# New places for the scan stage's pieces, and a new order of the C, W_v, W_qk, W_o and W_down transfers

### What does this kernel compute?

```
xz = x @ W_in;  xc, r = split(xz)
xs = causal_conv(xc, conv_w, 4 taps, full 256x256 per tap) + conv_b
u  = silu(xs);  dbc = u @ W_x
delta = softplus(dbc[:, :128] @ W_dt + b_dt);  Bm, Cm = the 16 + 16 columns that follow
h[l, d, n] = exp(delta * A) * h[l-1, d, n] + delta * u * Bm      (scan over 512 tokens, n = 16)
y[l, d] = sum_n h[l, d, n] * Cm[l, n] + u * D
x1 = layernorm(x + (y * silu(r)) @ W_out + xs)
score = x1 @ w_router;  the 64 best tokens of each batch, 256 in all, are gathered
attention of 16 heads (8 key and value heads) over the 256 chosen tokens, rope, W_o; gated feed-forward
the gated result replaces the chosen rows;  out = layernorm(x1 + that)
```

### What was edited?

All eight tables and LAST_TAIL get new contents. On PE, cv1c of a batch moves from the first step to the end of step 14 of the batch before, where ga now stands too; cv0a, cv0b and cv0c stand together at the end of step 10; bc moves from step 6 to step 8, r0 from step 1 to step 3, cs from a fourth batch's first step to the third batch's last. ACT, DVE and POOL follow; on POOL s5 and s6 move up by one product each, on DVE the ranks end one step sooner. In the fourth batch hs moves from step 5 to 3, hp from 6 to 5, ht from 8 to 9. On SP the C transfers 29 and 30 move ahead of W_v, and W_o and W_down move behind W_q and W_k. No instruction is added or removed.

```diff
--- before.py
+++ after.py
@@ -32,78 +32,72 @@
 
 
 PE_MID = {
-    0: (('cs', -2),),
-    1: (('r0', 1),),
-    6: (('bc', 1),),
-    8: (('xT1', 2),),
-    9: (('cr', 1),),
-    10: (('cv0a', 2), ('cv0b', 2), ('sb', -1)),
-    12: (('cv0c', 2), ('cv0d', 2)),
-    14: (('cv1a', 2), ('pf', -1)),
-    15: (('ga', -1),),
+    4: (('dl0', 1),),
+    7: (('xT0', 2),),
+    8: (('bc', 1), ('xT1', 2)),
+    14: (('pf', -1),),
+    15: (('cs', -1),),
 }
 PE_END = {
-    0: (('cv1c', 1),),
-    2: (('cv1d', 1),),
-    3: (('r1', 1),),
-    4: (('dl0', 1), ('dl1', 1)),
+    0: (('cv1d', 1),),
+    3: (('r0', 1), ('r1', 1)),
+    4: (('dl1', 1),),
     5: (('o0', -1), ('o1', -1)),
-    6: (('xT0', 2),),
-    13: (('du0', 1), ('du1', 1)),
-    14: (('cv1b', 2),),
+    9: (('cr', 1),),
+    10: (('cv0a', 2), ('cv0b', 2), ('cv0c', 2), ('sb', -1)),
+    12: (('cv0d', 2),),
+    13: (('du0', 1), ('cv1a', 2), ('du1', 1)),
+    14: (('cv1b', 2), ('ga', -1), ('cv1c', 2)),
 }
 ACT_MID = {
-    4: (('cv1d', 1),),
-    6: (('o0', -1),),
-    7: (('bc', 1),),
-    9: (('xT1', 2),),
-    13: (('cv0d', 2), ('du0', 1)),
+    1: (('cs', -2),),
+    3: (('cv1d', 1),),
+    5: (('dl0', 1),),
+    10: (('cr', 1),),
+    13: (('du0', 1),),
+    14: (('du1', 1),),
 }
 ACT_HEAD = {
     4: (('su', 1),),
-    5: (('dl0', 1),),
-    7: (('s1', 1), ('xT0', 2)),
-    9: (('s2', 1),),
-    10: (('la1', -1),),
+    6: (('o0', -1),),
+    9: (('bc', 1), ('s2', 1), ('xT1', 2)),
 }
 ACT_REST = {
-    0: (('cs', -2),),
     5: (('dl1', 1),),
-    6: (('o1', -1),),
-    9: (('cr', 1), ('la0', -1)),
+    7: (('o1', -1), ('s1', 1), ('xT0', 2)),
+    9: (('la0', -1),),
+    10: (('la1', -1),),
     11: (('s3', 1),),
-    13: (('du1', 1),),
-    15: (('ga', -1),),
+    12: (('cv0d', 2),),
+    14: (('ga', -1),),
 }
 DVE_MID = {
-    3: (('y1', -1),),
-    7: (('ls1', -1),),
-    11: (('k0', -1), ('s4', 1), ('k1', -1)),
-    12: (('k2', -1),),
-    13: (('k3', -1),),
-    14: (('pf', -1),),
+    2: (('y0', -1),),
+    12: (('k1', -1),),
 }
 DVE_AT = {
-    1: (('y0', -1),),
+    2: (('y1', -1),),
     6: (('ls0', -1),),
+    7: (('ls1', -1),),
     10: (('s3', 1),),
-    11: (('s5', 1),),
-    12: (('s6', 1),),
+    11: (('s4', 1), ('s5', 1), ('k0', -1)),
+    12: (('k2', -1), ('k3', -1), ('s6', 1)),
+    14: (('pf', -1),),
 }
 POOL_HEAD = {
     8: (('lp0', -1),),
-    12: (('s5', 1),),
+    12: (('s6', 1),),
 }
 POOL_MID = {
-    3: (('g0', -1), ('g1', -1)),
     7: (('rs', 1),),
-    12: (('s6', 1),),
+    11: (('s5', 1),),
 }
 POOL_AT = {
+    2: (('g0', -1), ('g1', -1)),
     8: (('lp1', -1),),
 }
-LAST_TAIL = ('y0', 'y1', 'g0', 'g1', 'q0', 'q1', 'o0', 'q2', 'q3', 'ls0', 'o1', 'lp0', 'ls1', 'q4', 'lp1', 'q5', 'q6', 'la0', 'la1', 'sb', 'q7', 'k0', 'q8', 'k1', 'k2', 'k3', 'v0', 'q9', 'q10', 'pf', 'q11', 'ga', 'v1', 'cs')
-NORM_AT = {5: 'hs', 6: 'hp', 7: 'hr', 8: 'ht'}
+LAST_TAIL = ('y0', 'y1', 'g0', 'g1', 'q0', 'q1', 'q2', 'o0', 'q3', 'ls0', 'o1', 'lp0', 'ls1', 'lp1', 'q4', 'la0', 'q5', 'q6', 'la1', 'sb', 'k0', 'q7', 'k1', 'q8', 'k2', 'v0', 'k3', 'q9', 'q10', 'q11', 'pf', 'v1', 'ga', 'cs')
+NORM_AT = {3: 'hs', 5: 'hp', 7: 'hr', 9: 'ht'}
 FIRST_LATE = {0: ("cv1b",), 1: ("cv1c",), 2: ("cv1d",), 3: ("r0", "r1")}
 FIRST_LATE_ACT = {3: ("cv1d",)}
 LATE = ("cv1b", "cv1c", "cv1d", "r0", "r1")
@@ -557,7 +551,7 @@
             for g in range(1, NCW):
                 widen_c(g)
             load_x(2)
-            for g in range(NCW, B * NPAIR - 3):
+            for g in range(NCW, B * NPAIR - 1):
                 if g % NPAIR == 0:
                     widen_delta(g // NPAIR)
                 if g == NPAIR:
@@ -572,14 +566,12 @@
             sp.wait_ge(du_ready, KD * B)
             sp.wait_ge(res_ready, B)
             load("w_v", w_v, wv.rearrange("(k p) n -> p k n", p=P))
-            widen_c(B * NPAIR - 3)
-            load("w_o", w_o, wo.rearrange("(h p) n -> p h n", p=P))
-            widen_c(B * NPAIR - 2)
-            load("w_dn", w_dn, w_down.rearrange("(f p) n -> p f n", p=P))
             widen_c(B * NPAIR - 1)
             wait_drained(sp, ("o1", B - 2))
             load("w_qk", w_qk[:, :, 0:N_HEADS * HEAD_DIM], wq.rearrange("(k p) n -> p k n", p=P))
             load("w_qk", w_qk[:, :, N_HEADS * HEAD_DIM:], wk.rearrange("(k p) n -> p k n", p=P))
+            load("w_o", w_o, wo.rearrange("(h p) n -> p h n", p=P))
+            load("w_dn", w_dn, w_down.rearrange("(f p) n -> p f n", p=P))
             sp.wait_ge(scanned, NU)
             sp.wait_ge(weighed, B * NST)
             load("w_gu", w_gu[:, :, 0:FF], w_gate.rearrange("(k p) n -> p k n", p=P))
```

### Where does the old version spend its time?

How to read it: one execution, slowest core, us unless ns; L and a number is a source line. 1 busy time by engine, 2 the same in 40 slices (tenths; PEclk the granted TensorE clock), 3 DMA queues, 4 the chain that set the end, 5 groups by cost and what they waited for, 6 DMA issues and landing times.

```text
span 438.6 us, 6333 instructions
## 1 busy us (share of the span) xinstructions
PE 389.4 (89%) x2015; PEld 241.1 (55%) x2015; DVE 283.3 (65%) x523; ACT 284.5 (65%) x610; POOL 278.5 (64%) x268
## 2 busy tenths in 40 slices
PE   5897899979999999999887989794878996999994
PEld 3443454535545545545444546351665785888893
DVE  0502699679675889775889799992367394553442
ACT  4337589995978997688994897960353563544320
POOL 3001057886898899888898999994453266544112
PEclk9999999989999999999986999988888998999998
DMA  7200521105111104111004125657500000112000
GB/s 228 80 4 7 127 89 50 47 27 115 67 51 49 38 26 104 41 50 50 28 27 102 43 83 170 153 181 223 205 0 1 1 2 0 50 66 79 2 0 24
DMA packets 18324, 29.51 MB, mean 67 GB/s; under 512 B 1754, under 2 KB 10292, under 8 KB 18036
## 3 DMA queue, kind: packets, MB, share of 16 engines
q1 hardware_dynamic: 18196, 28.85, 21.8%
q0 software_dynamic: 96, 0.26, 0.2%
HBM read 22.30 MB, written 2.62 MB: 57 GB/s over the span
## 4 chain that ended last, share of the span: by engine, by line
PE 60%; ACT 17%; DVE 7%; issue 7%; POOL 7%; DMA 1%; SPq 1%; ACTq 0%; DVEq 0%; POOLq 0%
PE bank L613 12%; PE bank L597 11%; PE bank L737 8%; ACT loop_buf L1092 7%; ACT front_a L1102 4%; PE bank L764 3%; PE bank L924 3%; PE bank L659 3%; PE bank L635 3%; POOL state L1612 3%; PE bank L900 2%; PE bank L807 2%; PE bank L699 2%; PE bank L932 2%; PE bank L677 2%
## 5 line engine op out<-in xcount | busy, mean ns | idle before, releaser
L1243 DVE TENSOR_TENSOR_SCAN state<-front_a,bank 128x512 f32<-128x512 f32 x88 | 103.5, 1206 | 22.4 <-PE bank L597 19.3
L597 PEld LDWEIGHTS bank<-ident,loop_buf 128*128 128x128 f32 x512 | 60.8, 147 | 66.9 <-issue 28.7
L597 PE MATMUL bank<-ident,loop_buf 128*128 128x128 f32 x512 | 82.3, 290 | 15.0 <-ACT loop_buf L1092 13.5
L1102 ACT ACTIVATE front_a<-loop_buf,a_neg 128x512 f32<-128x512 f32 x128 | 86.2, 713 | 10.1 <-DVE state L1243 8.4
L1092 ACT ACTIVATE loop_buf<-copy,b_rows 128x256 f32<-128x256 f32 x190 | 79.0, 496 | 0.1
L613 PE MATMUL bank<-front_c,conv_raw 128*128 128x512 f32 x128 | 59.1, 599 | 2.2 <-ACT front_c L959 1.8
L1612 POOL TENSOR_TENSOR state<-state,c_own 128x1024 f32<-128x1024 f32 x22 | 52.7, 2399 | 10.7 <-DMA c_own<-c_stage 6.2
L1612 POOL TENSOR_TENSOR state<-state,front_a 128x1024 f32<-128x1024 f32 x22 | 53.8, 2450 | 8.6 <-DVE state L1243 8.4
L737 PE MATMUL bank<-state,fold 128*64 128x512 f32 x176 | 52.5, 673 | 6.8 <-POOL state L1612 6.8
L1243 DVE TENSOR_TENSOR_SCAN copy<-front_a,bank 128x512 f32<-128x512 f32 x40 | 47.0, 1205 | 8.6 <-PE bank L597 6.7
L1625 POOL TENSOR_TENSOR loop_buf<-copy,b_rows 128x512 f32<-128x512 f32 x31 | 34.4, 1111 | 23.8 <-ACT copy L959 19.9
(11 more groups left out here) (219 smaller groups left out, 677.9 us busy)
## 6 DMA issues: line engine op xcount, KB each, us to landing
front_a<-c_stage SPq DMA_DIRECT2D x16, 256.0 KB
loop_buf<-front_b SPq DMA_DIRECT2D x32, 128.0 KB, 2.4
c_own<-c_stage SPq DMA_DIRECT2D x16, 256.0 KB
copy<-in_L_attn_x SPq DMA_DIRECT2D x4, 512.0 KB, 5.5
front_b<-in_L_ffn_wo SPq DMA_DIRECT2D x1, 2048.0 KB, 19.8
copy<-in_L_ffn_wq SPq DMA_DIRECT2D x1, 2048.0 KB, 15.4
out<-x SPq DMA_DIRECT2D x4, 512.0 KB, 3.0
conv_raw<-in_L_attn_conv_w SPq DMA_DIRECT2D x2, 512.0 KB, 3.8
```

Of the source, the lines that this page charges most:

```text
L597: return pe.transpose(dst, src, ident[:])
L1102: act.activation(decay[:, u % NDA, :], delta_wide[:, b % 2, k, :], ACT.Exp, scale=a_neg[:, k, m:m + 1]).then_inc(decay_made, 1)
L1243: dve.tensor_tensor_scan(state[t % NH][:, j, :], decay[:, u % NDA, :], bank[BU_BANK[u % NBU]][:], 0.0, ALU.mult, ALU.add).then_inc(scanned, 1)
```

### How long did it take before?

| | |
|---|---|
| runs of the kernel before | 439.43, 444.21, 440.61 us; median 440.61 |
| profiled execution | 440.3 us, of which the span from the first to the last instruction is 438.6 us |
| mean granted clock of PE | 0.958 of full speed |
| busy share of the span | PE 89%, DVE 65%, ACT 65%, POOL 64% |
| scans (first to last) | 54.4 to 299.1 us; the batches start at 54.4, 116.3, 181.3 and 247.1 us |

### What was predicted before the run?

PE's work bounds it to 217 us, then POOL's products and their waits, with C and W_k late at the end. Savings of 1.6 + 6.2 + 0.8 + 0.9 + 1.8 = 11.3 from 440.3 give 429.0 us, range 423.5 to 436.0.

### Did it help?

Change in run time: -3.0%.

The changed kernel takes 431.21 us (median of 10 runs, 424.8 to 434.56), the kernel before, run beside it, 441.16 (10 runs, 439.14 to 444.33): ratio 0.970, 95% interval 0.964 to 0.976. This ratio rests on the faster runs alone; the two medians give 0.977. The forecast was 429.0, range 423.5 to 436.0. The profiled execution of the changed kernel took 422.4 us (span 420.7), less than any of these ten runs; what it was spared is the subject of half of the experiments.

A forecast was written before the change was run, and what follows sets the result against it.

The forecast's parts named there:

- (a): New places of the pieces in the scan stage: 1.6 us saved, between 5.0 saved and 6.8 lost.
- POOL's new wait for the logarithm: POOL's s5, moved up one product, would wait 2.5 us for ACT's logarithm, offsetting 2.4 us of waits lost.
- (b): C transfers ahead of W_o and W_down: POOL's 6.2 us wait goes, and the last state sum gains 0.8.
- (c): W_q and W_k issued earlier on SP's queue: q0 directly follows PE's last state sum, 0.9 us saved.
- the first rival: End of the scans: W_k takes C's place as the late transfer, only the tail's 1.8 us remains, 438.5 us; chance 0.06.
- (d): New order of the tail, with k0 and the second norm row sooner: 1.8 us saved.
- an end that the forecast had named and not taken: Tail: the gather, 3.57 us at half clock, might fall into a full-clock stretch, 0 to 1.8 us more saved.
- Edits at nothing: Moves priced at zero: cos/sin product, gather, norm rows, and W_v, W_o and W_down on SP's queue.
- One sign: Scan stage, listed under what would show the forecast right: the fourth batch ends 1 to 3 us sooner.
- second: First two batches: longer PE blocks at steps 10 and 14 make DVE wait, 6.8 us lost, 437.4 us; chance 0.10.
- third rival: Turn of the batch: late ACT z leaves PE idle, 4.9 us at each of three turns, 445.3 us; chance 0.04.
- The fourth: Rival over the whole kernel: every term comes out at its good end, 423.8 us; chance 0.18.

The follow-up runs named there:

- the change's first profile: The changed kernel as it stands, profiled against the kernel before: this execution took 422.4 us (span 420.7).
- the second profile: The changed kernel run once more, nothing altered: profiled execution 431.25 us; median of its 6 runs 431.12 us, ratio 0.975 to the kernel before.
- the three instructions are freed: Changed kernel with DVE's norm-row square and scaling moved to ACT and its choice of rows given an accumulator: 423.0 us, ratio 0.958 to the kernel before.

### Why was the prediction right in the time and wrong in two steps?

*(a) The tables.* Mis-sized. The forecast gave 1.6 us; the POOL product that ended at 297.2 ends 6.1 sooner. Two terms were off.
- o1 of the third batch ends 2.93 us sooner (207.48 instead of 210.41), not 1.0. The forecast counted PE's waits from 96 us on; the gain lies just ahead of that. PE's timeline of the kernel before, and below it that of the change:

```profile
89.05 0.30 PE L597 MATMUL bank<-ident,loop_buf 128*128 128x128 f32 x1 [1.57 <-ACT loop_buf L1092]
...
90.93 1.92 PE L737 MATMUL bank<-state,fold 128*64 128x512 f32 x4
```

```profile
88.68 0.30 PE L589 MATMUL bank<-ident,loop_buf 128*128 128x128 f32 x1 [0.41 <-ACT loop_buf L1084]
...
90.56 1.08 PE L729 MATMUL bank<-state,fold 128*64 128x512 f32 x4
```

  PE waited 1.57 us for ACT's z and then had a granted clock of 0.51 for 3.4 us; with 0.41 us of wait the clock stayed at 1.00. That is 1.2 + 1.7 = 2.9 us, the second term an estimate (half of the 3.4 us), and PE, hardly idle from there to o1, hands it on. The reason is in part the forecast's own: bc's products (0.65 us from 86.61) now fill part of the wait.
- POOL's new wait for the logarithm (2.5 us) did not come. The logarithm's old end less the 1 us by which PE was thought to lead was the wrong date: ACT ends it at 226.12, 3.5 us sooner than before, of which 2.9 are the lead of o1. POOL, held up by two products of 3.4 us, is free at 226.25. POOL and ACT:

```profile
222.87 3.41 POOL L1604 TENSOR_TENSOR state<-state,front_a 128x1024 f32<-128x1024 f32 x1
226.25 2.37 POOL L1591 TENSOR_TENSOR front_b<-front_b 128x1024 f32<-128x1024 f32 x1
...
236.65 1.04 POOL L1617 TENSOR_TENSOR loop_buf<-copy,b_rows 128x512 f32<-128x512 f32 x1
...
225.06 1.06 ACT L1035 ACTIVATE front_b<-front_c 128x1024 f32<-128x1024 f32 x1
```

  The wait of 1.46 us for du did go, as forecast (no wait at 236.65), and came back when s5 was put back. So 2.9 at o1, the 0.60 ahead of z, and 1.46 + 0.92 make 5.9 of the 6.1 us.

*(b) C ahead of the weights.* As forecast: 6.2 and 0.7 (0.8 forecast), and 7.8 with c when done alone.

*(c) W_q and W_k.* q0 follows directly, 0.9 as forecast. The term was small, but the order carries the rest: undone, it costs 6.25 us at q0. So the first rival was averted by this edit and not by C's place alone. The rule of the Trainium skill that the forecast weighed ("DMA: Bandwidth & Descriptors", "Queues, rings and completion order"), by which W_k could land up to 5.2 us late behind C, shows little: from issue to landing 19.3 us instead of 18.1. (The 301.2 that the forecast calls POOL's end there is the end of PE's last state sum by its own numbers.)

*(d) The tail.* The order gave 1.4 us up to the one-hot rows, alone and in the change, where 1.8 was forecast. That the tail's list alone came to 1.8 is luck, as PE's clock made up the difference. In the change's first profile it is 3.0, as the gather took 1.93 us instead of 3.57, an end that the forecast had named and not taken; in the second 1.8, with half clock ahead of the gather.

*Edits at nothing.* Here the forecast failed: "Norm rows: the same instructions, h1T even a step later; their reader q0 comes after all scans." It asked who reads the rows and not what stands behind the instruction on DVE, nor what stretches it. The row that told of it was there: the square took 1.33 us before, the second half's, with POOL idle, 0.42. The price was 7.65 us at the last scan.

So 429.0 against 431.2 is partly luck, a cancellation: from profile to profile 6.7 us more gain than summed (18.0 against 11.3), in (a), (d) and after, and in the second profile 8.85 lost again, 7.65 of it at a place priced at nothing. One sign missed with it: the fourth batch was to end 1 to 3 us sooner and ended 5.6 sooner in the first profile and 2.0 later in the second. The second and third rival did not come: the first two batches took 61.7 and 64.9 us (before 61.9 and 65.0), and the turn into the fourth batch came sooner. The fourth, 423.8, is what the kernel does when nothing is held: 422.4 in the profile, 423.0 once the three instructions are freed.

### What carries over to other kernels?

When an edit makes POOL run without breaks, list what DVE has to do beside it that reads two operands from SBUF or is a plain tensor_scalar there: an instruction of 0.4 us can take as long as POOL's whole run, and the scans behind it pay. Move such instructions to ACT or give them a form that is not held, before any reordering. And when the runs of one kernel fall into two groups, take a profile of each and compare instruction by instruction: one row that differs says more than any sum.

### What did the runs show of the hardware?

POOL held DVE's square for 7.50, 7.52 and 8.74 us, the scaling for 2.51, and a compare of 128x4 values for up to 2.41 (with the queue alone, in the second batch), each ending within 0.3 us behind the end of a POOL operation. The Trainium skill, page "SBUF — State Buffer", section "Who interferes with whom", has a DVE instruction with two SBUF inputs, or in a two-port mode, block fully against a GpSimd instruction that reads SBUF, and excepts tensor_scalar with an accumulator. The trace agrees with both: the compare took 0.16 us in every batch in that form. Unexpected was that the hold need not end with the POOL operation that began it: the square was passed over at four changes from one POOL operation to the next in the long cases, and let in at the first in the short ones, in two profiles from starts 10 ns apart. What decides between the two was not tried and stays open.
